# Message passing with gathered rows: the paced fills between gathers are replaced by waits for the progress of two other engines

## The chip, the cores and the metric

The kernel runs on one core of a Trainium2 chip. The metric is device time in microseconds (us), the median of several runs. A core has five engines with instruction queues of their own: TensorE (PE, matrix products), VectorE (DVE), ScalarE (ACT), GpSimd (POOL, which here issues indirect DMAs) and SyncE (SP, which issues plain DMAs). They synchronize by semaphores.

## The reference

A graph with 6250 nodes of 64 features and 200,000 edges, sorted by target `dst`. All in float32.

```python
xn   = (x - mean) * rsqrt(var + 1e-5) * gamma + beta      # per feature, over the nodes
xi, xj = xn[dst], xn[src]
feat = concatenate([xi, xj - xi], axis=-1)                # 200000 x 128
h    = relu(feat @ W1 + b1)                               # hidden 128
msg  = h @ W2 + b2                                        # 64
agg  = segment_max(msg, dst, num_segments=6250)           # 0 where a node has no edge
out  = layernorm(x + relu(agg), axis=-1)
```

## The kernel before

The first matrix product is split in two tables over the nodes: `xn @ (W1a - W1b)` for the target (in `a_dram`, three bf16 parts) and `xn @ W1b` for the source (in `b_dram`, 512 bytes a row). The edges are worked through in NI = 196 steps of 2 x 512 edges. In each step TensorE builds the hidden layer in `ps_h` (L1214 or L1231/L1233 for the source part, L1224 for the target part by a one-hot product), ScalarE applies the relu (L697), TensorE computes the messages (L1199), VectorE a running maximum along the sorted edges (L1002), TensorE transposes it (L1205), ScalarE copies the rows out (L692), and TensorE sums them by node (L1243).

The source part of a step comes in one of three ways:

- Steps 0 to 12 without step 10 ("narrow", NX = 12): GpSimd gathers rows of `x` into `xs` (L501, 92 indirect DMAs, one for 128 edges of one half), and TensorE transposes them and multiplies.
- 28 "picked" steps (10, 17, 24, 30, 37, ... 185, 191, six or seven steps apart): no gather. VectorE builds one-hot tiles of the source node (`oh`, L928), and TensorE multiplies them with the table of nodes (`ps_g`, L1155 and L1162). A picked step needs 49 tiles, which are spread over the steps before it, some seven to a step; from step 190 on there are none.
- The other 156 steps ("wide"): GpSimd gathers rows of `b_dram` into one of NXB = 8 slots of `xb` (L519, 8 indirect DMAs a step, 1248 in all), and TensorE transposes them straight into `ps_h` (L1214).

So the code from a picked step to the next has six or seven steps with 49 tile products, and in it five or six steps with gathers; this text calls it a segment.

GpSimd's queue holds, in this order: some constants, the 92 narrow gathers (once the index table is there), the 1248 wide gathers (once `b_dram` is written), and seven scatters of the last results (L535). Before the first gather of a wide step it waits until the slot is free: for TensorE's count `wide_ps` of the transposition eight wide steps earlier, or, for the first steps, `x_ps`. Behind every gather stands a fill (`space`, L492): a memset of a scratch tile of 128 x 192 floats, and a wait for this memset. It computes nothing; it keeps the gathers apart. TensorE waits in `rows_wide` for the eight gathers of its step.

The order on the other engines is written out by hand, step by step: in step k ScalarE takes the rows of step k-2 (`rows_sb`), then the hidden layer of step k (`hid_sb`); VectorE picks, scans step k-1 (`run_ready`) and builds tiles (`oh_ready`, with a lead given by the list `ahead`). SyncE loads keys, resets and target rows of a window of two steps (`kb`, `rb`, `aw`) four windows ahead.

Of the kernel before, what the change touches and what calls it, by code (L numbers as in the profile page):

```python
# [6 lines left out]
def edge_conv_program(nc, x, src, dst, gamma, beta, W1, b1, W2, b2, out):  # L7
# [13 lines left out]
    P = 128  # L21
    N, C = x.shape
# [11 lines left out]
    NI = -(-E // (2 * WE)) * WI  # L34
    NW = -(-(NI // WI) // WB) * WB
    NI = NW * WI
# [9 lines left out]
    AG = -(-TH // TG)  # L46
    AU = 2 * AG - (TN % 2 if TH % TG == 1 else 0)
# [4 lines left out]
    REST = 8  # L52
    NX = 12
    NXB = 8
    NS = 4
    LB = NW - WB
    GROUPS = [(w, w + WB) for w in range(0, LB, WB)] + [(LB, NW - 2), (NW - 2, NW - 1), (NW - 1, NW)]
# [18 lines left out]
    ahead = [min(total, max(sum(fill[0:k + 1]) + AHEAD if k else 0, min(k, 2) * NOH // 2)) for k in range(NI + 1)]  # L76
    gathered = [k for k in range(NI) if k not in picked]
# [7 lines left out]
    def wide_rows(k):  # L85
        return k in gathered and gathered.index(k) >= NX
# [2 lines left out]
        return (i + NX // 2) % NXB  # L89

    taken = [k for k in range(NI) if not wide_rows(k)]


    def sides(k):
        return 1 if k == 0 else 2
# [14 lines left out]
    with ctx:  # L110
        def sb(name, shape, dt=f32):
            return ctx.enter_context(nc.sbuf_tensor(name, shape, dt))
# [4 lines left out]
        def sem(name):  # L117
            return ctx.enter_context(nc.semaphore(name))
# [65 lines left out]
        col_row = sb("col_row", [1, P], i32)  # L184
        msg = sb("msg", [C1, P])
        acc = sb("acc", [P, C1])
        spacer = sb("spacer", [P, 3 * C])
        nrm = sb("nrm", [P, 5])

        src_tv = src_t[:, :].rearrange("p (h b e) -> p h b e", h=2, b=NB)  # L190
        src_b = src_t[0:PN, 0:2 * GE]
# [22 lines left out]
        step = step_t[0:NW, :, :]  # L214
        sums = step_t[:, :, :].rearrange("p h e -> p (h e)")[0:ROWS, 0:WB * C].rearrange("p (w c) -> p w c", c=C)
        res, cen = part[:, :], part_sq[:, :]
        xblk, cen_sq, yblk = spacer[:, 0:C], spacer[:, C:2 * C], spacer[:, 2 * C:3 * C]
        xt = best[:, 0:TH * PN]
        xt_v = xt.rearrange("p (q e) -> p q e", e=PN)
        fold = best[:, TH * PN:TH * PN + P]  # L220
# [65 lines left out]
        hid_ps, hid_sb = sem("hid_ps"), sem("hid_sb")  # L286
# [2 lines left out]
        acc_ps, added = sem("acc_ps"), sem("added")  # L289
        end_step, end_sq, end_std, xwin_used = sem("end_step"), sem("end_sq"), sem("end_std"), sem("xwin_used")  # L290
        y_ready, y_out, tail_out = sem("y_ready"), sem("y_out"), sem("tail_out")
        spaced = sem("spaced")

        g_in, g_pair_in, g_x_ps, g_x_sb = sem("g_in"), sem("g_pair_in"), sem("g_x_ps"), sem("g_x_sb")
        g_hid_ps, g_hid_sb, g_msg_ps, g_msg = sem("g_hid_ps"), sem("g_hid_sb"), sem("g_msg_ps"), sem("g_msg")
# [181 lines left out]
        def _(pool):  # L477
# [8 lines left out]
            pool.iota(part_col[:, :], pattern=[[0, 1]], base=0, channel_multiplier=1,  # L486
                      allow_small_or_imprecise_dtypes=True).then_inc(consts_ready, 1)

            handshakes = [0]

            def space():
                pool.memset(spacer[:, :], 0.0).then_inc(spaced, 1)  # L492
                handshakes[0] += 1
                pool.wait_ge(spaced, handshakes[0])

            def gather(g):
                k = gathered[g]
                b, q = divmod(k * TG, SB)
                for t in range(TG):
                    for h in range(sides(k)):  # L500
                        pool.indirect_dma_start(xs[:, g, t, h, :], None, x[:, :],  # L501
                                                bass.IndirectOffsetOnAxis(ap=src_ix[:, b, q + t, h:h + 1], axis=0))\
                            .then_inc(rows_in[g], 16)
                        space()

            def gather_wide(i):
                k = gathered[NX + i]
                u = wide_slot(i)
                if i == 0:
                    pool.wait_ge(b_first, 32)  # L510
                    pool.wait_ge(b_out, 32 * (AG - 1))
                if i >= NXB:
                    pool.wait_ge(wide_ps, i - NXB + 1)
                elif i >= NXB - NX // 2:
                    pool.wait_ge(x_ps, 2 * u + 2)
                b, q = divmod(k * TG, SB)
                for t in range(TG):
                    for h in range(2):
                        pool.indirect_dma_start(xb[:, u, t, h, :], None, b_dram[:, :],  # L519
                                                bass.IndirectOffsetOnAxis(ap=src_ix[:, b, q + t, h:h + 1], axis=0))\  # L520
                            .then_inc(wide_in[u], 16)
                        space()

            pool.wait_ge(src_ix_ready, 2)
            for g in range(NX):
# [820 lines left out]
```

## Time and profile before

| | before |
|---|---|
| median of 3 runs | 2068.32 us (2067.57 to 2068.68) |
| profiled execution, its own time | 2069.23 us |
| span of its instructions | 2067.2 us |
| TensorE busy, mean granted clock | 1729.0 us (84%), 0.914 |
| GpSimd busy | 1663.3 us (80%) |
| VectorE, ScalarE busy | 1295.9 us (63%), 874.6 us (42%) |
| DMA | 202.41 MB, mean 98 GB/s |

The profile is of one execution on the chip. Its chain of work starts at the last instruction and goes back, at each step, to what released it or to the instruction before it on its engine; "issue" there is time in which an engine waited for nothing that the profile shows. Groups of instructions are named by line, engine, operation, and the tiles written and read; they give the busy time, the mean length of one, and the idle time of the engine just before them with what ended it. A granted clock of 1 is TensorE's full 2.4 GHz; the other level is 1.2 GHz, and a mean between them is a mixture.

### The profile page before, as it was taken

Reading aid. Unit: us, or ns where it says so; the run is one execution under the profiler, and the core shown is the slowest. Engines: PE = TensorE matmul, PEld = TensorE weight load, DVE = VectorE, ACT = ScalarE, POOL = GpSimd, SP = SyncE. Lnnn points to the kernel's source line nnn. Section 1 sums busy time; section 2 is a strip of 40 time slices with the busy share of each in tenths; the row PEclk is TensorE's granted clock in tenths of the full one; section 3 lists DMA queues with packets and bytes.
Section 4 is the critical chain, followed back from the end, with each engine's and each line's share of the span. In section 5 each row is a group of like instructions: output and inputs, shape, how many; then the busy total and the mean of one; then the engine's idle time right before and its main releaser. Section 6 shows DMA issues by size and latency. Waiting matters only on the chain.

```text
span 2067.2 us, 33322 instructions
## 1 busy us (share of the span) xinstructions
PE 1729.0 (84%) x12305; PEld 915.8 (44%) x12305; DVE 1295.9 (63%) x2070; ACT 874.6 (42%) x968; POOL 1663.3 (80%) x2696
## 2 busy tenths in 40 slices
PE   4599999788988788878988888987978888988884
PEld 3344555444444444444444444444444444444442
DVE  5477877556657567656666565764765665756642
ACT  4455545433444344433443343433434433434341
POOL 7878878888888888888888888888888888888886
PEclk7699999899989899999999999999989999999896
DMA  6633434333333333334333433433334333433231
GB/s 175 219 74 103 105 107 105 92 94 88 96 99 96 91 104 89 97 87 106 91 95 91 105 83 86 116 92 82 103 90 106 88 96 90 104 83 104 77 83 27
DMA packets 132844, 202.41 MB, mean 98 GB/s; under 512 B 74828, under 2 KB 76937, under 8 KB 132648
## 3 DMA queue, kind: packets, MB, share of 16 engines
q0 software_dynamic: 43440, 85.03, 19.6%
q1 hardware_dynamic: 87946, 115.04, 17.6%
q8 instruction: 97, 1.59, 0.3%
q14 instruction: 67, 0.55, 0.1%
q10 hardware_dynamic: 1294, 0.20, 0.1%
HBM read 189.19 MB, written 12.60 MB: 98 GB/s over the span
## 4 chain that ended last, share of the span: by engine, by line
POOL 71%; issue 17%; PE 8%; SPq 2%; DVE 1%; DMA 1%; ACT 1%; ACTq 0%; POOLq 0%; another core or an unknown queue 0%; DVEq 0%
POOL xb L519 55%; POOL spacer L492 16%; PE ps_g L1155 3%; PE ps_g L1162 1%; PE ps_mr L1199 1%; SPq L391 1%; DMA src_t<-in_src 0%; PE ps_h L1233 0%; PE ps_acc L1243 0%; PE ps_mr L1205 0%; PE ps_h L1224 0%; PE ps_h L1214 0%; SPq L365 0%; SPq L350 0%; SPq L377 0%
## 5 line engine op out<-in xcount | busy, mean ns | idle before, releaser
L519 POOL DMA_INDIRECT xb<-b_dram,src_ix x1248 | 1191.9, 955 | 361.0 <-issue 258.9
L928 DVE TENSOR_SCALAR oh<-ps_k 128x1024 bf16<-128x1024 bf16 x1372 | 850.4, 680 | 1.0
L1155 PE MATMUL ps_g<-oh,xtab 128*128 128x512 bf16 x2744 | 627.3, 380 | 0.9 <-issue 0.5
L1002 DVE TENSOR_TENSOR_SCAN runmax<-rb,runmax,ps_mr 128x512 f32<-128x512 bf16 x196 | 250.2, 1277 | 266.0 <-PE ps_mr L1199 240.7
L1155 PEld LDWEIGHTS ps_g<-oh,xtab 128*128 128x128 bf16 x2744 | 253.2, 98 | 351.0 <-issue 71.6
L692 ACT ACTIVATE best<-ps_mr 128x512 f32<-128x512 f32 x196 | 117.0, 597 | 642.3 <-PE ps_mr L1205 368.2
L697 ACT ACTIVATE hid<-ps_h,bias 128x1024 f32<-128x1024 f32 x196 | 218.6, 1116 | 388.2 <-PE ps_h L1224 229.0
L492 POOL MEMSET spacer<- 128x192 f32 x1340 | 366.3, 273 | 1.7
L1214 PE MATMUL ps_h<-ident,xb 128*128 128x128 f32 x1248 | 193.1, 306 | 203.2 <-DMA xb<-b_dram,src_ix 198.6
L981 DVE TENSOR_TENSOR best<-ps_acc,last_key 128x336 f32<-128x336 f32 x196 | 99.3, 507 | 410.2 <-PE ps_mr L1205 218.0
L1162 PE MATMUL ps_g<-oh,xtab 128*64 128x512 bf16 x2744 | 338.0, 386 | 1.1 <-issue 0.7
L1199 PE MATMUL ps_mr<-hid,w 128*64 128x512 f32 x784 | 240.4, 695 | 70.1 <-issue 34.5
L1214 PEld LDWEIGHTS ps_h<-ident,xb 128*128 128x128 f32 x1248 | 162.0, 158 | 215.2 <-issue 205.8
L653 ACT ACTIVATE best<-best,ones 126x1024 bf16<-126x1024 bf16 x196 | 225.5, 1150 | 6.4
L649 ACT ACTIVATE best<-kb,minus_key 126x1024 bf16<-126x1024 bf16 x196 | 223.2, 1139 | 0.0
L1162 PEld LDWEIGHTS ps_g<-oh,xtab 128*64 128x64 bf16 x2744 | 151.7, 112 | 118.0 <-issue 21.7
L1243 PEld LDWEIGHTS ps_acc<-best 128*42 128x42 f32 x3136 | 126.0, 126 | 137.4 <-issue 131.6
L1224 PE MATMUL ps_h<-best,aw 126*128 126x512 bf16 x392 | 134.9, 429 | 1.8 <-ACT best L653 1.0
L1243 PE MATMUL ps_acc<-best 128*42 128x65 f32 x3136 | 132.4, 230 | 1.8 <-DVE best L981 1.1
L1205 PE MATMUL ps_mr<-ident,runmax 128*128 128x128 f32 x784 | 121.1, 278 | 5.3 <-DVE runmax L1002 4.3
L1199 PEld LDWEIGHTS ps_mr<-hid,w 128*64 128x64 f32 x784 | 42.9, 150 | 183.3 <-issue 137.1
L1205 PEld LDWEIGHTS ps_mr<-ident,runmax 128*128 128x128 f32 x784 | 96.4, 142 | 51.3 <-issue 13.8
(182 smaller groups left out, 631.4 us busy)
## 6 DMA issues: line engine op xcount, KB each, us to landing
kb<-keys_dram SPq DMA_DIRECT2D x98, 504.0 KB
rb<-reset_dram SPq DMA_DIRECT2D x98, 256.0 KB
xb<-b_dram,src_ix POOLq DMA_INDIRECT x1248
src_t<-in_src SPq DMA_DIRECT2D x56, 256.0 KB
aw<-a_dram SPq DMA_DIRECT2D x196, 31.5 KB
a_dram<-oh SPq DMA_DIRECT2D x6, 672.0 KB
xwin<-xp_dram SPq DMA_DIRECT2D x196, 10.5 KB
out<-y SPq DMA_DIRECT2D x182, 10.5 KB
```

Of the source, the lines that this page charges most:

```text
L492: pool.memset(spacer[:, :], 0.0).then_inc(spaced, 1)
L519: pool.indirect_dma_start(xb[:, u, t, h, :], None, b_dram[:, :], bass.IndirectOffsetOnAxis(ap=src_ix[:, b, q + t, h:h + 1], axis=0))\
L649: act.activation(onehot[:, k % 2, :, :], kb[0:SR, s, :].rearrange("p (h e) -> p h e", h=2)[:, :, i * GE:(i + 1) * GE], ACT.Abs, bias=minus ...
L653: act.activation(onehot[:, k % 2, :, :], onehot[:, k % 2, :, :], ACT.Relu, bias=ones[0:SR, 0:1], scale=-1.0).then_inc(onehot_ready, 1)
L697: act.activation(hid[:, k % 2, :, :], ps_h[:, :, :], ACT.Relu, bias=bias1[:, :]).then_inc(hid_sb, 1)
L928: dve.tensor_scalar(oh[0:PN, n % NOH, :], node_keys_ps, n % TN + 0.5, None, ALU.is_equal).then_inc(oh_ready, 1)
L1002: dve.tensor_tensor_scan(runmax[:, (k - 1) % 2, :], rb[:, s, i * GE:(i + 1) * GE], ps_mr[:, :], runmax[:, k % 2, GE - 1:GE], ALU.add, ALU. ...
L1155: last = pe.matmul(ps_g[:, h, :], xtab[0:PN, t, 0:2, :].rearrange("p w c -> p (w c)"), oh[0:PN, n % NOH, h * GE:(h + 1) * GE], start=t == ...
L1162: pe.matmul(ps_g[h * C:(h + 1) * C, h, :], xtab[0:PN, n % TN, 2, :], oh[0:PN, n % NOH, h * GE:(h + 1) * GE], start=False, stop=False)
L1199: last = pe.matmul(ps_mr[h * C:(h + 1) * C, :], w2[:, :], hid[:, j % 2, h, :], start=True, stop=True)
L1214: last = pe.matmul(ps_h[:, h, t * P:(t + 1) * P], xb[:, u, t, h, :], ident[:, :], is_transpose=True, start=t == 0, stop=False)
L1243: last = pe.matmul(ps_acc[h * 64:h * 64 + SL, p * C1:(p + 1) * C1], pick[:, j % 2, t * 2 + h, :], rows[:, j % 2, t * 2 + h, :], start=(i = ...
```

## The change

The fills and their semaphore go. Instead a gather waits for the progress of other engines. For the narrow gathers a table (`tables_at`) names twelve places, two gather groups apart at most, and the semaphore value each waits for: work of ScalarE and VectorE on the tables ahead of the loop. For the wide gathers `progress(m)` turns the number m of the gather (0 to 1247) into a step and a quarter: a line that rises evenly from step 13 to step 196, less a lead that falls evenly from 10.5 steps to 5. The four quarters of a step are the rows taken by ScalarE, its hidden layer, VectorE's scan, and VectorE's tiles. Each gather from step 2 on waits for its quarter; many neighbours share one. The first gathers wait for step 2, quarter 2, the last one for step 190, quarter 3. Besides, three scratch tiles that shared the fills' tile (used only in a second path for unsorted input, which doesn't run here) get tiles of their own.

```diff
+    LEAD = (10.5, 5.0)
+    def progress(m):
+        last = 8 * (len(gathered) - NX)
+        step = gathered[NX] + (NI - gathered[NX]) * m / last
+        return divmod(int(4 * (step - LEAD[0] + (LEAD[0] - LEAD[1]) * m / last)), 4)
-        spacer = sb("spacer", [P, 3 * C])
+        xblk = sb("xblk", [P, C])
+        cen_sq = sb("cen_sq", [P, C])
+        yblk = sb("yblk", [P, C])
-            def space():
-                pool.memset(spacer[:, :], 0.0).then_inc(spaced, 1)
-                handshakes[0] += 1
-                pool.wait_ge(spaced, handshakes[0])
+            tables_at = {(3, 2): (weights_ready, 1), (4, 0): (a_lo, 1), (4, 2): (a_lo, 4), (5, 0): (a_lo, 6), (5, 2): (a_lo, 8),
+                         (6, 0): (a_lo, 10), (6, 2): (a_lo, AU), (7, 0): (b_odd, 2), (7, 2): (b_odd, AU - AG),
+                         (8, 0): (flag_ready, 1), (8, 2): (last_r_ready, 1), (9, 0): (last_r_ready, 2)}
             def gather(g):
                 for t in range(TG):
+                    if (g, t) in tables_at:
+                        pool.wait_ge(*tables_at[g, t])
                     for h in range(sides(k)):
                         pool.indirect_dma_start(xs[:, g, t, h, :], None, x[:, :], ...)
-                        space()
             def gather_wide(i):
                 for t in range(TG):
                     for h in range(2):
+                        step, quarter = progress(8 * i + 2 * t + h)
+                        if step >= 2 and quarter == 0:
+                            pool.wait_ge(rows_sb, step - 1)
+                        if step >= 2 and quarter == 1:
+                            pool.wait_ge(hid_sb, step + 1)
+                        if step >= 2 and quarter == 2:
+                            pool.wait_ge(run_ready, step)
+                        if step >= 2 and quarter == 3:
+                            pool.wait_ge(oh_ready, ahead[step])
                         pool.indirect_dma_start(xb[:, u, t, h, :], None, b_dram[:, :], ...)
-                        space()
```

## Rows read from the trace of the kernel before

**Rows 1.** The page: busy times by engine, and the chain that ended last
```profile
PE 1729.0 (84%) x12305; PEld 915.8 (44%) x12305; DVE 1295.9 (63%) x2070; ACT 874.6 (42%) x968; POOL 1663.3 (80%) x2696
...
POOL 71%; issue 17%; PE 8%; SPq 2%; DVE 1%; DMA 1%; ACT 1%; ACTq 0%; POOLq 0%; another core or an unknown queue 0%; DVEq 0%
```

**Rows 2.** The page's groups: busy us, mean ns | idle before, releaser
```profile
L519 POOL DMA_INDIRECT xb<-b_dram,src_ix x1248 | 1191.9, 955 | 361.0 <-issue 258.9
L928 DVE TENSOR_SCALAR oh<-ps_k 128x1024 bf16<-128x1024 bf16 x1372 | 850.4, 680 | 1.0
...
L492 POOL MEMSET spacer<- 128x192 f32 x1340 | 366.3, 273 | 1.7
```

**Rows 3.** Waits of POOL, whole span: us in total, times, longest us
```profile
POOL xb L519 <- PE ps_h L1214: 0.3, 1, 0.3
```

**Rows 4.** Timeline, POOL, mid loop: start, us, line, operation [idle before <-releaser]
```profile
1001.23 0.95 POOL L519 DMA_INDIRECT xb<-b_dram,src_ix  x1 [0.27 <-issue]
1002.18 0.27 POOL L492 MEMSET spacer<- 128x192 f32 x1
1003.71 0.95 POOL L519 DMA_INDIRECT xb<-b_dram,src_ix  x1 [1.25 <-issue]
```

**Rows 5.** Timeline, POOL: the first narrow and the first wide gather
```profile
5.30 1.14 POOL L501 DMA_INDIRECT xb<-in_x,src_ix  x1 [2.70 <-DVE src_ix L782]
...
150.03 0.95 POOL L519 DMA_INDIRECT xb<-b_dram,src_ix  x1 [1.68 <-issue]
```

**Rows 6.** Timeline at the end: last gather, two scatters, the last wide step's transpositions
```profile
2041.95 0.95 POOL L519 DMA_INDIRECT xb<-b_dram,src_ix  x1 [0.27 <-issue]
...
2044.19 1.60 POOL L535 DMA_INDIRECT out<-y,tail_ix  x1 [1.01 <-issue]
...
2045.91 1.97 PE L1214 MATMUL ps_h<-ident,xb 128*128 128x128 f32 x8 [2.96 <-DMA xb<-b_dram,src_ix]
2046.10 1.58 POOL L535 DMA_INDIRECT out<-y,tail_ix  x1 [0.30 <-issue]
```

**Rows 7.** Windows: length, busy PE, PEld, DVE, ACT, POOL, clock, DMA, GB/s
```profile
237.60:295.40 57.80, 56.22 (x432) 30.02 (x434) 44.31 (x69) 29.46 (x32) 46.40 (x76) 1.00 0.33 86
295.40:348.50 53.10, 52.24 (x394) 27.52 (x396) 39.68 (x62) 25.35 (x26) 41.93 (x70) 1.00 0.44 121
...
420.80:497.60 76.80, 59.44 (x432) 31.68 (x432) 42.71 (x66) 29.27 (x30) 62.08 (x101) 0.91 0.34 91
```

**Rows 8.** Timeline, ACT: hidden activations of steps 17, 24, 30, 32, 191, 192, 195
```profile
237.63 1.12 ACT L697 ACTIVATE hid<-ps_h,bias 128x1024 f32<-128x1024 f32 x1 [1.55 <-PE ps_h L1231]
...
295.39 1.12 ACT L697 ACTIVATE hid<-ps_h,bias 128x1024 f32<-128x1024 f32 x1 [1.55 <-PE ps_h L1231]
...
348.52 1.12 ACT L697 ACTIVATE hid<-ps_h,bias 128x1024 f32<-128x1024 f32 x1 [1.55 <-PE ps_h L1231]
...
364.21 1.12 ACT L697 ACTIVATE hid<-ps_h,bias 128x1024 f32<-128x1024 f32 x1 [0.71 <-PE ps_h L1224]
...
2007.12 1.11 ACT L697 ACTIVATE hid<-ps_h,bias 128x1024 f32<-128x1024 f32 x1 [1.44 <-issue]
...
2011.48 1.12 ACT L697 ACTIVATE hid<-ps_h,bias 128x1024 f32<-128x1024 f32 x1 [0.54 <-issue]
...
2048.77 1.11 ACT L697 ACTIVATE hid<-ps_h,bias 128x1024 f32<-128x1024 f32 x1 [6.92 <-PE ps_h L1224]
```

**Rows 9.** Waits of PE from 345 to 2007 us
```profile
PE ps_h L1214 <- DMA xb<-b_dram,src_ix: 188.8, 47, 9.6
```

**Rows 10.** Timeline, DVE ahead of the loop: last copy of the second table, last picks
```profile
65.19 0.68 DVE L867 COPY oh<-ps_mr 128x512 f32<-128x512 f32 x1
...
73.84 1.23 DVE L901 SCALAR_TENSOR_TENSOR best<-step_t,best 98x1024 f32<-98x1024 f32 x1
```

**Rows 11.** Timeline, PE, mid loop: a step's transpositions with no wait
```profile
1006.00 1.04 PE L1214 MATMUL ps_h<-ident,xb 128*128 128x128 f32 x8
```

**Rows 12.** Line 519 alone: duration ns minimum/median/maximum, first and last start
```profile
L519 POOL DMA_INDIRECT xb<-b_dram,src_ix x1248: 952/952/1372, 150.0 to 2042.0; - x179
```

More of the change, by code:

```diff
@@ L216, in edge_conv_program @@
         res, cen = part[:, :], part_sq[:, :]
-        xblk, cen_sq, yblk = spacer[:, 0:C], spacer[:, C:2 * C], spacer[:, 2 * C:3 * C]
         xt = best[:, 0:TH * PN]
@@ L291, in edge_conv_program @@
         y_ready, y_out, tail_out = sem("y_ready"), sem("y_out"), sem("tail_out")
-        spaced = sem("spaced")
         g_in, g_pair_in, g_x_ps, g_x_sb = sem("g_in"), sem("g_pair_in"), sem("g_x_ps"), sem("g_x_sb")
@@ L487, in _ @@
                       allow_small_or_imprecise_dtypes=True).then_inc(consts_ready, 1)
-            handshakes = [0]
-            def space():
-                pool.memset(spacer[:, :], 0.0).then_inc(spaced, 1)
-                handshakes[0] += 1
-                pool.wait_ge(spaced, handshakes[0])
+            tables_at = {(3, 2): (weights_ready, 1), (4, 0): (a_lo, 1), (4, 2): (a_lo, 4), (5, 0): (a_lo, 6), (5, 2): (a_lo, 8),
+                         (6, 0): (a_lo, 10), (6, 2): (a_lo, AU), (7, 0): (b_odd, 2), (7, 2): (b_odd, AU - AG),
+                         (8, 0): (flag_ready, 1), (8, 2): (last_r_ready, 1), (9, 0): (last_r_ready, 2)}
             def gather(g):
```

## The prediction

> **What bounds the kernel now.** I read the page's busy times and its chain first. TensorE is busy 84% of the span and GpSimd 80%, so the busy shares don't decide it; the chain does: 71% of it is GpSimd, and its largest entries are the wide gathers and the memset behind each of them [rows 1]. The list of groups gives the reason. 1248 gathers cost 1191.9 us, 1340 fills 366.3 us, and ahead of the gathers lie 361.0 us of short idle times, most of them put down to "issue", so to GpSimd's own queue [rows 2]. GpSimd's waits confirm that nobody holds it back: in the whole run one wide gather waited 0.3 us for TensorE to free its slot [rows 3]. The timeline shows the beat: gather 0.95, fill 0.27, gap 0.27, together 1.50 us, and now and then a gap of 1.25 [rows 4]; these long gaps, 19 in all, come every 64 gathers. From the first wide gather at 150.03 to the last at 2041.95 [rows 5, 6] there are 1247 beats of 1.517 us in the mean: GpSimd never rests, and the loop runs at its pace.
>
> That TensorE could go faster is seen where it did. Early on, the slots still hold a lead: in the windows from 237.6 us its clock is 1.00 and it is busy 56.2 of 57.8 and 52.2 of 53.1 us; from 420.8 it is busy 59.4 of 76.8 us at a mean clock of 0.91 [rows 7]. Between the hidden activations of step 17 and step 24 lie 57.76 us (seven steps, 49 tile products), between 24 and 30 53.13 us (six steps, 49 tiles) [rows 8]. From 345 to 2007 us TensorE waits 188.8 us for gathers [rows 9].
>
> **The change, part by part.** Unit of the sum: the profiled execution, span 2067.2 us in a run of 2069.23 us, so 2.0 us lie around the span; the median of the runs is 0.9 us lower than this run.
>
> *Fills taken away.* Each gather loses a memset of 0.273 us and the gap of 0.27 us behind it, 0.545 us. What gap comes in their place, the wide gathers can't show, since none follows another directly. Lower bound: a fill starts at the moment its gather ends (1002.18 against 1001.23 + 0.95 [rows 4]), so 0. Nearest row for an indirect DMA right behind another: the scatters at the end, with 0.30 us [rows 6]. Upper bound: these 0.30 and the whole 0.27 that the fill's wait shows now, for a wait in front of every gather, 0.57. I take 0.30, as it is the same kind of instruction without a fill. The long gap adds (1.25 - 0.27)/64 = 0.015. New beat: 0.952 + 0.30 + 0.015 = 1.27 us, between 0.97 and 1.54 (today's).
>
> *Waits put in.* Nearly every wide gather gets one. A wait that is already met should cost little: the gather at 1001.23 is the first of its eight and carries today's slot wait, and has the same gap of 0.27 as the last gather of all, which carries none [rows 4, 6]. Behind a waiting gather only later gathers are queued, and at the very end the seven scatters; who waits for them is TensorE's transposition of that step's rows. By the formula the waits open 1248 gathers between progress 2.5 and 190.75, some 188 steps; at 8.4 us a step (1406.9 us for 167 steps, below) that is 1.27 us a gather, just the new beat, so GpSimd runs along the gate. The last gather opens in step 190, more than four steps before its use in step 195, some 20 us at the pace of the last steps below, for a transfer that takes 4 us (2041.95 to the transposition at 2045.91 [rows 6]). No gather opens less than four steps ahead. The gate starves nobody; at the start the eight slots bind before it.
>
> *Narrow gathers and their table waits.* 92 of them run from 5.30 to shortly before 150 us [rows 5]. Without fills each loses 0.545 - 0.30 = 0.245 us, together 22.5 us, and the first wide gather moves from 150.0 to about 127 us. The new waits follow VectorE's table work, as the copies of the second table (done at 65.9 us) and the last picks (75.1 us) [rows 10]. At 1.27 us each the narrow gathers behind these two, number 56 and number 68, are due at 5.3 + 1.27 x 56 = 76 us and at 92 us: later than what they wait for, so the waits cost nothing. The steps up to 13, which use these rows, don't wait for them today, so nothing is gained there either. The scratch tiles made separate again take no time.
>
> **The sum.** GpSimd: the last gather starts at 127 + 1247 x 1.27 = 1711 us, its rows are there at 1715. TensorE, from step 24 at 295.4 us to step 191: 167 steps, which are 17 segments of seven steps and 8 of six: 17 x 57.76 + 8 x 53.13 = 1406.9, so step 191 comes at 1702.3 instead of 2007.1 [rows 8], 304.8 us earlier. As a cross-check: 188.8 us of that are the waits of [rows 9]; the rest are shorter waits and instructions that ran behind a wait at the lower of the two clock levels (the eight transpositions of a step take 1.04 us at 1006.00 without a wait and 1.97 us at 2045.91 behind one of 2.96 us, as at 2.4 and at 1.2 GHz [rows 6, 11]). The norm work, every 14 steps, lies only partly in the two segments; it costs nothing visible: steps 30 to 32, which carry it, take 15.7 us [rows 8], under two mean steps of 8.4. Last four steps: 4.4 measured from 191 to 192; the 37.3 us from 192 to 195 [rows 8] hold waits for gathers, without which I estimate 4.4, 7 and 10.5: together 26.3. From the last hidden activation at 2048.77 [rows 8] to the end 18.4 us, as now. 1702.3 + 26.3 + 18.4 = 1747.0 span, and 2.0 around it: 1749, or 1748 by the median. Next behind the removed bound is TensorE itself; in a segment at full speed VectorE is busy 44.3 and ScalarE 29.5 of 57.8 us [rows 7].
>
> The rows of step 195 are wanted 2.9 us before its activation (2045.91 against 2048.77), so at 1725.7. GpSimd meets this up to a beat of (1725.7 - 4.0 - 127)/1247 = 1.279 us. My 1.27 is just under it: this is the weak joint of the sum, and it gives way on one side only. Faster gathers bring nothing more, slower ones cost 12.5 us for each 0.01 us.
>
> **Rivals.** (A) The sum: TensorE bounds, 1730 to 1765. (B) GpSimd stays the bound, at a beat over 1.28: span = 127 + 1247 x beat + 25.2 (last gather to the end, 2041.95 to 2067.2). 1.30 gives 1773 + 2 = 1775, 1.36 gives 1850, and the upper end is rival C's time. For it: the gap is read from scatters, and 0.01 us decides. Against it: the gaps of 0 behind gathers. (C) The beat doesn't shorten: the 0.55 us behind a gather is its own aftermath, which the fill only covers. Then nothing moves, 2068. Against it: the scatters follow after 0.30. (D) Slower: an indirect DMA without a pause costs what the scatters cost, 1.58 + 0.30 = 1.88 us. Place: GpSimd's queue, in the whole loop. The first wide gather comes at about 5 + 92 x 1.88 + 5 = 183, and the time is 183 + 1247 x 1.895 + 25 + 2 = 2573. It turns from gain to loss at a beat of about (2041.95 - 127)/1247 = 1.536. Against it: the scatter behind a pause of 1.01 us took 1.60, no less than the one behind 0.30 [rows 6], so their length isn't from crowding. (E) TensorE's clock doesn't hold through an unbroken run: a seven-step segment has 59.4 us of TensorE work at the mean clock of 0.91 against 56.2 at 1.00 [rows 7], 3.2 us more in 25 segments, 1828. Against it: two segments in a row had 1.00. (F) Gathers without fills meet VectorE's tile builds more often and wait for them: builds fill 850.4 of 2067.2 us, 41%, at 0.68 us each [rows 2]; half a build in 41% of the gathers adds 0.14, beat 1.41, 127 + 1758 + 27 = 1912. Against it: gathers have minimum and median 952 ns beside these same builds [rows 12]. The Trainium skill, SBUF — State Buffer, section Who interferes with whom, has a rule by which F could come: GpSimd and a VectorE instruction in certain modes, tensor_scalar among them, exclude each other for a whole instruction. By that rule the gathers would come in two lengths; the row shows nothing of it for these builds, so F gets little.
>
> **How the numbers follow.** A 0.56, B 0.26, C 0.06, D 0.06, E 0.03, F 0.03. The prediction is A's 1748. The range starts at 1732 (A, with a tail some 15 us shorter) and goes to 1850, which takes in B up to a beat of 1.36, the nearer and likelier 0.20 of it, and E; left out are the slower part of B, C, D and F, together 0.21. Faster by over 0.2% (about what a measurement of this kernel can tell from no change): A, B, E and F, 0.88. Same: C, 0.06. Slower: D, 0.06.
>
> **What would show it.** Right: GpSimd's share of the chain falls from 71% to a small part and TensorE's takes its place; gathers stay at 952 ns, about 0.30 us apart where two follow at once; the first wide gather comes near 127 us; segments take 57.8 and 53.1 us at a clock near 1.00 to the end; step 191 comes near 1702; the 188.8 us of waiting for gathers are nearly gone. B shows as waits for gathers that grow toward the end while GpSimd waits for no progress; C as 0.5 us between gathers; D and F as gathers of well over 1 us; E as a clock under 1 without waits. The prediction is wrong if the beat of unfilled gathers is over 1.28 us, or if a wait for ScalarE's or VectorE's progress stands right before a late transposition.

## The result and the profile after

The change makes the kernel slower: 2236.26 us against 2066.99 us beside it (medians of 8 runs each), a ratio of 1.0828, 95% interval 1.0804 to 1.0852. The forecast was 1748 us.

| | before | after |
|---|---|---|
| profiled execution, its own time (span) | 2069.23 us (2067.2) | 2244.31 us (2242.4) |
| TensorE busy, mean granted clock | 1729.0 us, 0.914 | 1777.5 us, 0.915 |
| GpSimd busy | 1663.3 us | 1291.4 us |
| middle distance between the starts of two wide gathers ("beat" below) | 1.497 us | 1.252 us |
| hidden activation of steps 0, 10, 24, 191 | 78.4, 180.8, 295.4, 2007.1 | 104.6, 232.8, 389.1, 2194.7 |
| wait of TensorE's transpositions for gathers, whole span | 198.6 us | none listed |

The chips differ in what the kernel before takes (2063 to 2067 us on some, 2191 to 2204 us on others), so each run below is compared with the kernel before on its own chip, in the same series. Where no interval is given, the kernel was run once, or twice where two times are given.

The page of the kernel after, busy times, chain and groups (columns as in [rows 1] and [rows 2]; line 532 is the wide gather that was line 519, 704 the rows that were 692, 993 the pick of VectorE that was 981):

```profile
PE 1777.5 (79%) x12305; PEld 914.2 (41%) x12305; DVE 1292.7 (58%) x2070; ACT 865.4 (39%) x968; POOL 1291.4 (58%) x1356
...
PE 46%; another core or an unknown queue 28%; ACT 17%; issue 7%; DVE 2%; ACTq 0%; POOLq 0%; DVEq 0%
...
L532 POOL DMA_INDIRECT xb<-b_dram,src_ix x1248 | 1187.7, 952 | 871.7 <-issue 358.1
L993 DVE TENSOR_TENSOR best<-ps_acc,last_key 128x336 f32<-128x336 f32 x196 | 99.3, 507 | 677.7 <-remote 430.5
L704 ACT ACTIVATE best<-ps_mr 128x512 f32<-128x512 f32 x196 | 117.1, 597 | 960.0 <-remote 542.6
```

GpSimd has left the chain (it was 71% [rows 1]), as forecast, and the gathers are as long as before [rows 2]. But TensorE has only 46% of the chain. 28% belongs to nobody: "another core or an unknown queue", though the program runs on one core. The waits of the kernel after (us in total, times, longest) say who stands there:

```profile
ACT best L704 <- remote: 542.6, 86, 9.2
DVE best L993 <- remote: 430.5, 92, 6.8
...
POOL xb L532 <- ACT best L704: 335.2, 116, 9.1
...
PE ps_mr L1211 <- ACT best L704: 220.4, 94, 6.4
...
POOL xb L532 <- PE ps_h L1226: 53.8, 10, 13.2
...
POOL xb L532 <- ACT hid L709: 46.0, 27, 3.1
```

ScalarE's rows (line 704) and VectorE's picks (line 993) both read what TensorE's transposition of the running maximum (line 1217, called the turn here) and its sums have left in PSUM. "remote" means that the profile finds no engine's work that ends where the wait ends. TensorE's next messages (line 1211) and the next gathers wait for these rows in turn. The kernel before has the same two waits, in a view that the prediction did not use:

```profile
ACT best L692 <- remote: 161.1, 33, 7.9
...
DVE best L981 <- remote: 135.1, 35, 6.7
```

One step of the kernel after, from its timeline (start, us, engine, line; weight loads and some lines left out):

```profile
1000.72 0.95 POOL L532 DMA_INDIRECT xb<-b_dram,src_ix  x1 [2.61 <-ACT best L704]
...
1002.02 0.95 POOL L532 DMA_INDIRECT xb<-b_dram,src_ix  x1 [0.35 <-ACT hid L709]
...
1003.27 0.95 POOL L532 DMA_INDIRECT xb<-b_dram,src_ix  x1 [0.30 <-issue]
...
1004.52 0.95 POOL L532 DMA_INDIRECT xb<-b_dram,src_ix  x1 [0.30 <-issue]
...
1005.77 0.94 POOL L532 DMA_INDIRECT xb<-b_dram,src_ix  x1 [0.31 <-issue]
...
1006.54 0.60 PE L1217 MATMUL ps_mr<-ident,runmax 128*128 128x128 f32 x4
...
1006.97 1.04 PE L1226 MATMUL ps_h<-ident,xb 128*128 128x128 f32 x8
1007.02 0.95 POOL L532 DMA_INDIRECT xb<-b_dram,src_ix  x1 [0.30 <-issue]
...
1007.85 0.60 PE L1236 MATMUL ps_h<-best,aw 126*128 126x512 bf16 x2
1009.38 0.60 ACT L704 ACTIVATE best<-ps_mr 128x512 f32<-128x512 f32 x1 [5.42 <-remote]
1009.38 0.51 DVE L993 TENSOR_TENSOR best<-ps_acc,last_key 128x336 f32<-128x336 f32 x1 [3.67 <-remote]
...
1010.03 0.20 PEld L1211 LDWEIGHTS ps_mr<-hid,w 128*64 128x64 f32 x4 [2.08 <-ACT best L704]
...
1010.73 0.95 POOL L532 DMA_INDIRECT xb<-b_dram,src_ix  x1 [2.76 <-ACT best L704]
```

The turn ends at 1006.54 + 0.60 = 1007.14. ScalarE has been idle for 5.42 us and VectorE for 3.67 us, and yet both start at 1009.38, 2.24 us after the turn. The turn itself isn't late: TensorE started the products of line 1236, which stand behind it in its queue, at 1007.85. The trace also records when each semaphore was raised: the turn's at 1009.36, that of the transpositions of line 1226 (ended 1008.01) at 1009.45, that of line 1236 (ended 1008.45) at 1009.50. So three updates of TensorE were held and came out together, 2.3 to 2.5 us after the start of the last gather of a burst of six (1007.02). TensorE, whose loads had stood still for 2.08 us, starts the messages at 1010.03, and the next gathers, which wait for the rows of ScalarE, set out for the next burst at 1010.73.

This isn't an accident of one step. From the end of the turn to the first of its two readers it is over 1 us in 112 of the 196 steps of the kernel after, and in 54 of the kernel before. Summed over all steps these times are 363.7 us after and 153.6 us before; step 191 came 187.6 us later, and 93.7 us of that were lost by step 24. In one segment, from step 17 to step 24, it looks like this (columns as in [rows 7]):

```profile
306.70:389.10 82.40, 64.76 (x432) 32.63 (x434) 44.93 (x70) 29.10 (x33) 45.45 (x48) 0.90 0.31 79
```

The same 432 products took 57.8 us at a clock of 1.00 before [rows 7]. Now TensorE is busy 8.5 us longer, behind its waits at a mean clock of 0.90, and idle 16.1 us longer (17.6 against 1.6).

The start, from GpSimd's timeline of the kernel after:

```profile
48.42 0.95 POOL L506 DMA_INDIRECT xb<-in_x,src_ix  x1 [5.47 <-DVE oh L853]
...
136.40 0.94 POOL L506 DMA_INDIRECT xb<-in_x,src_ix  x1 [0.31 <-issue]
152.46 1.02 POOL L532 DMA_INDIRECT xb<-b_dram,src_ix  x1 [15.11 <-DVE runmax L1014]
```

The work on the tables fell behind: the last copy of the second table ended at 91.1 us instead of 65.9 [rows 10]. Five of the new table waits therefore held the narrow gathers, for 5.47, 2.44, 1.43, 2.54 and 2.10 us. The narrow gathers were done at 137.3 us all the same, but step 0 was 26 us late and step 10 52 us, and the first wide gather waited 15.1 us for VectorE's scan.

### The profile page after: what moved, and what is told of

It reads as the page before. It is cut to its first block, busy times and chain, and to the rows that moved or that the text cites. A ratio compares the mean times of both kernels' runs of the same rounds, so it can differ in the third digit from the quotient of the medians.

```text
span 2242.4 us, 31981 instructions
## 1 busy us (share of the span) xinstructions
PE 1777.5 (79%) x12305; PEld 914.2 (41%) x12305; DVE 1292.7 (58%) x2070; ACT 865.4 (39%) x968; POOL 1291.4 (58%) x1356
## 3 DMA queue, kind: packets, MB, share of 16 engines
q1 hardware_dynamic: 87946, 115.04, 16.1%
## 4 chain that ended last, share of the span: by engine, by line
PE 46%; another core or an unknown queue 28%; ACT 17%; issue 7%; DVE 2%; ACTq 0%; POOLq 0%; DVEq 0%
PE ps_g L1167 17%; PE ps_g L1174 9%; PE ps_mr L1211 6%; ACT hid L709 4%; ACT best L661 4%; ACT best L665 4%; PE ps_mr L1217 3%; ACT best L704 3%; PE ps_h L1226 3%; PE ps_acc L1255 3%; PE ps_h L1243 2%; PE ps_h L1236 2%; ACT best L654 1%; ACT best L700 1%
## 5 line engine op out<-in xcount | busy, mean ns | idle before, releaser
L1167 PE MATMUL ps_g<-oh,xtab 128*128 128x512 bf16 x2744 | 665.7, 392 | 51.8 <-issue 50.8
L1174 PE MATMUL ps_g<-oh,xtab 128*64 128x512 bf16 x2744 | 369.5, 405 | 20.6 <-issue 19.5
L1174 PEld LDWEIGHTS ps_g<-oh,xtab 128*64 128x64 bf16 x2744 | 160.2, 117 | 155.9 <-issue 65.4
L1255 PEld LDWEIGHTS ps_acc<-best 128*42 128x42 f32 x3136 | 132.4, 132 | 140.3 <-issue 125.8
L1226 PE MATMUL ps_h<-ident,xb 128*128 128x128 f32 x1248 | 170.0, 277 | 11.8 <-issue 11.6
L1226 PEld LDWEIGHTS ps_h<-ident,xb 128*128 128x128 f32 x1248 | 144.5, 143 | 15.0 <-issue 14.8
L1255 PE MATMUL ps_acc<-best 128*42 128x65 f32 x3136 | 140.9, 238 | 1.9 <-DVE best L993 1.1
L1236 PE MATMUL ps_h<-best,aw 126*128 126x512 bf16 x392 | 121.4, 388 | 7.6 <-issue 6.2
L506 POOL DMA_INDIRECT xb<-in_x,src_ix x92 | 90.9, 988 | 43.8 <-issue 27.3
## 6 DMA issues: line engine op xcount, KB each, us to landing
xwin<-xp_dram SPq DMA_DIRECT2D x196, 10.5 KB
out<-y SPq DMA_DIRECT2D x182, 10.5 KB
```

The lines of the kernel that those rows point to most:

```text
L1167: last = pe.matmul(ps_g[:, h, :], xtab[0:PN, t, 0:2, :].rearrange("p w c -> p (w c)"), oh[0:PN, n % NOH, h * GE:(h + 1) * GE], start=t == ...
L1174: pe.matmul(ps_g[h * C:(h + 1) * C, h, :], xtab[0:PN, n % TN, 2, :], oh[0:PN, n % NOH, h * GE:(h + 1) * GE], start=False, stop=False)
L1226: last = pe.matmul(ps_h[:, h, t * P:(t + 1) * P], xb[:, u, t, h, :], ident[:, :], is_transpose=True, start=t == 0, stop=False)
L1255: last = pe.matmul(ps_acc[h * 64:h * 64 + SL, p * C1:(p + 1) * C1], pick[:, j % 2, t * 2 + h, :], rows[:, j % 2, t * 2 + h, :], start=(i = ...
```

## The experiments

Two theories stood at the beginning. **Bare gathers**: gathers 0.30 us apart hold back TensorE's semaphore updates; the fill, besides taking time, kept them far enough apart. **Waits**: the new waits tie GpSimd to ScalarE, whose rows wait for TensorE, so that a loop of waits forms, harmful by itself. The first four runs share a chip on which the kernel before took 2204.11 us (one run each).

**No fills and no new waits.** The changed kernel without both (the waits of the other three quarters go in the same way):

```diff
-                    if (g, t) in tables_at:
-                        pool.wait_ge(*tables_at[g, t])
...
-                        if step >= 2 and quarter == 0:
-                            pool.wait_ge(rows_sb, step - 1)
```

> The changed kernel with all its new waits taken out again: no fills and no waits, gathers held by the eight slots alone. Theory 1 (held signals: while gathers follow each other at 1.25 us, TensorE's semaphore updates are delivered late, until GpSimd pauses): slower than before, over 2150 us; step 10 again some 50 us late as the narrow gathers come back to back; updates of TensorE still 1 to 5 us behind the end of its transpositions. Theory 2 (the new waits tie gathers and ScalarE's rows into a loop, the fills have nothing to do with it): about 1750 us, as the prediction's sum had it, since GpSimd needs 127 + 1247 x 1.27 us and TensorE 1747.

Measured: 2446.15 us, a ratio of 1.110. Its waits:

```profile
ACT best L693 <- remote: 787.4, 112, 8.8
...
POOL xb L521 <- PE ps_h L1215: 421.3, 64, 14.6
```

So the missing fills do the harm without the waits, and more of it here than in the change (1.083, on another chip). GpSimd now runs ahead until a slot isn't free, and sends longer bursts: of eight gathers in the middle, against six in the change. The start is worse as well: step 0 came at 180.2 us, against 104.6 in the change, whose table waits stop the narrow gathers now and then.

**Fills and waits.** The changed kernel with a fill of 192 floats behind each gather:

```diff
+                        space()
```

> The changed kernel with the fills put back behind every gather, new waits kept. Theory 1 (held signals): the spacing is as before, so 2060 to 2100 us, and GpSimd rarely waits for progress. Theory 2 (the waits make the loop): 2200 us or more, with long waits of GpSimd for ScalarE's rows.

Measured: 2154.42 us, 0.977, and step 0 was back at 83.9 us. The time is over the forecast of 2060 to 2100, on a chip where the kernel before takes 2204; against that kernel the loss is gone. As this is one run, the kernel was timed again, ten times, on a chip where the kernel before took 2063.2:

> The changed kernel with the fills put back, now timed: 1 to 3% faster than before on the same chip, as the one look gave 2154 against 2204 us. Theory 2 (the waits do harm): slower than before.

Measured: 2062.95 us, ratio 1.0002 (0.9992 to 1.0012). The forecast gain of 1 to 3% isn't there: the waits cost nothing on that chip and bring nothing. Whether they bring 2% on the other kind of chip rests on the one run. The theory of the waits fell with these two and the first.

The two traces are of one kernel on both kinds of chip, and they show how the kinds differ. The first line is from the chip with 2204 us, the second from the chip with 2063:

```profile
ACT best L715 <- remote: 566.8, 85, 12.4
...
ACT best L715 <- remote: 250.8, 47, 9.2
```

At nearly the same beat (1.497 and 1.493) the first reader started over 1 us after the turn in 115 steps on the first chip and in 76 on the second.

**Fills behind the narrow gathers alone.** The change, with `space()` in `gather` but not in `gather_wide`:

> The changed kernel with fills behind the 92 narrow gathers alone; wide gathers as in the change. Theory 1 (held signals): the 52 us by which step 10 comes later than before shrink to under 10, the loop stays as slow as in the change, about 2185 us in all. Theory 2: nothing waits for narrow gathers there, so the start stays as late and the time at 2236 us.

Measured: 2261.19 us, 1.026. Step 0 came back, at 83.3 us, so the late start of the change belongs to the bare narrow gathers. Step 10 did not (230.1 us), although theory 1 had it so: wide gathers begin at 150 us and are bare. From step 24 to step 191 this kernel, with the new waits, took 1819.1 us, and the one without fills and waits 1932.5 us on the same chip. So with bare wide gathers the waits help.

**Every second fill.** The kernel before with

```diff
-                        space()
+                        if h == 1:
+                            space()
```

> The kernel before, with the fill behind every second wide gather instead of every one; no new waits. The mean beat is (1.25 + 1.50)/2 + 0.015 = 1.39 us. Theory 1 with a threshold (up to three gathers in a row leave TensorE's updates prompt, as in the trace of the change): GpSimd's beat sets the end, 150 + 1247 x 1.39 + 27 = 1910 us. Theory 1 without a threshold (any loss of pause holds updates longer): 2067 us or more. Theory 2 and the prediction's sum: 1910 us.

Measured: 2418.18 us, 1.097: beats of 1.25 and 1.50 in turn, and the loss is nearly that of no fills at all (1.110). The 1910 us of the theory with a threshold at three gathers in a row missed: half of the pauses don't bring half of the gain.

The next runs, with the kernel before at 2063.2 us, ask what in the fill counts. The change again, with

> The changed kernel itself, for comparison on the same chip as the next runs. Both theories: about 8% over the kernel before on the same chip.

took 2225.53 us (1.079). **A fill that isn't waited for** (three scratch tiles in turn, and a wait only for the fill two before):

```diff
+                if handshakes[0] >= 3:
+                    pool.wait_ge(spaced, handshakes[0] - 2)
-                pool.memset(spacer[:, :], 0.0).then_inc(spaced, 1)
+                pool.memset(spacer[:, handshakes[0] % 3, :], 0.0).then_inc(spaced, 1)
```

> The kernel before with the same fill behind every gather, but written in turn into three tiles and waiting for the fill two back, which is long done: GpSimd does the same work with hardly a pause; gather to gather about 0.95 + 0.27 + 0.30 = 1.52 us, as before. Theory 1a (TensorE's updates get through in time in which GpSimd issues no gather, whatever it does then): as before on the same chip, within 1%. Theory 1b (they get through only where GpSimd stands still for a semaphore): slower by 3% or more, with a median lag of its updates over 1 us.

Measured: 2372.54 us, 1.150, with a beat of 1.39, not the one expected, since the gap shrank as well:

```profile
1001.12 0.95 POOL L520 DMA_INDIRECT xb<-b_dram,src_ix  x1 [0.17 <-issue]
1002.06 0.28 POOL L494 MEMSET spacer<- 128x192 f32 x1
1002.51 0.95 POOL L520 DMA_INDIRECT xb<-b_dram,src_ix  x1 [0.17 <-issue]
```

**A fill of one float**, `pool.memset(spacer[:, 0:1], 0.0)`, which keeps the wait and takes the length:

> The kernel before with a fill of one column instead of 192: memset about 0.06 to 0.1 us, then its wait as now, so a beat of about 1.3 us. Theory 1a: distance is what counts, and it is nearly that of no fill, so 5% or more slower than before on the same chip. Theory 1b: the stand for the semaphore is still there behind every gather, so no slower than before, and 1790 to 1900 us if the updates come promptly (150 + 1247 x 1.3 + 27 = 1798).

Measured: 2464.38 us, 1.194, beat 1.33, and 658.6 us of "remote" ahead of ScalarE's rows. So a fill without its wait doesn't protect, nor does the wait behind a fill of one float; what both runs have in common is a beat under that of the kernel before.

How long a gather needs can be read from the updates that were held. I took each burst (gathers whose starts lie less than 1.6 us apart), and the time from the start of its last gather to the moment when a held update of TensorE was recorded. If each gather occupies something for longer than the beat, this time grows by the difference with each gather more:

| run | beat | median, burst length | growth for one gather | beat + growth |
|---|---|---|---|---|
| after | 1.252 | 2.15 (5), 2.78 (9) | 0.158 | 1.41 |
| fill of one float | 1.331 | 2.20 (8), 3.14 (16) | 0.118 | 1.45 |
| fill without its wait | 1.391 | 1.91 (8), 2.38 (16) | 0.059 | 1.45 |
| every second fill | 1.375 in the mean | 2.16 (8), 2.83 (16) | 0.084 | 1.46 |

Three beats give the same sum, 1.45 to 1.46; the change's own short bursts, only six of them of nine gathers, give a little less. This is an estimate, and the third theory of the later expectations: **beside its visible 0.95 us a gather occupies a path for some 1.45 us, and an update of TensorE that comes while the path has a backlog waits until it is drained.** ScalarE's and VectorE's updates were prompt (median 0.01 us after the end of the work).

It says that a beat just over 1.45 is enough. **Fills of 160 and 120 floats** (`spacer[:, 0:160]`, `spacer[:, 0:120]`), here on a chip with the kernel before at 2200.0 us:

> The kernel before with a fill of 160 columns instead of 192; beat about 0.952 + 0.246 + 0.27 = 1.468 us. Theory 3 (behind GpSimd's 0.95 us each gather occupies a path of its own for about 1.45 us, and TensorE's updates get through only when that path has no backlog; read from how the release after a burst moves back by 0.06 us a gather at a beat of 1.39, 0.12 at 1.33, 0.20 at 1.25): the beat is still over 1.45, so the loop follows it, 1248 x 0.027 = 34 us less, about 2030 us, 1.6% faster. Rival (every shortening of the pause holds updates longer, there is no threshold): slower than before.

> The same with 120 columns; beat about 1.434 us, just under 1.45. Theory 3: the backlog grows by some 0.015 us a gather in a queue that never stops, so updates are held for long whenever a run of gathers is long: 2150 us or more, worse than before although the beat is 4% shorter. Rival (no threshold, smooth): close to the kernel with 160 columns, within 2% of it.

Measured: 2286.53 us (1.0424, 1.0346 to 1.0502) at a beat of 1.470, and 2404.97 us (1.093) at 1.433. The forecast for 160 missed: on this chip 1.47 isn't enough. The backlog doesn't explain that. In the run of 160 the held updates came 1.77 us after the last gather of eight and 1.88 us after the last of sixteen, so it grows by 0.014 us a gather, to a sum of 1.48, and still the kernel loses 4%. The 1.45 is what a gather takes in a backlog, and not the distance at which all is well; what more is needed the theory doesn't say. **Does the path carry bytes or rows?** Half the bytes of each row, and half the rows, in the kernel without fills and waits:

```diff
-                        pool.indirect_dma_start(xb[:, u, t, h, :], None, b_dram[:, :],
+                        pool.indirect_dma_start(xb[:, u, t, h, 0:C], None, b_dram.rearrange("n (a c) -> (n a) c", c=C),
```

> The kernel without fills and without waits, its wide gathers fetching 256 bytes a row instead of 512 (the right half of each row is not loaded and the rows are other ones, so the sums are not the reference's; the order of work is the same). If the path is occupied by bytes: 1.45 falls to about 0.7 us, no backlog at a beat of 1.25, and the loop runs at GpSimd's or TensorE's pace, 1750 to 1850 us. If by descriptors, by rows or by a fixed cost of a gather: as without fills before, 15% or more over the kernel before, release moving back by about 0.2 us a gather.

```diff
+                        pool.indirect_dma_start(xb[0:64, u, t, h, :], None, b_dram[:, :],
```

> The kernel without fills and without waits, its wide gathers fetching 64 rows of 512 bytes instead of 128 (the other partitions are not loaded, so the sums are not the reference's). If the path is occupied by rows (or bytes): no backlog, and 1750 to 1850 us, less where a gather of 64 rows is shorter on GpSimd too. If a gather has a fixed cost there: 15% or more over the kernel before.

Measured: 2446.71 us (1.112) and 2485.14 us (1.130), no better than with whole gathers (2446.15, 1.110, on another chip of this kind). Halving the rows shortened the gather itself a little, so the beat fell to 1.21:

```profile
1003.66 0.90 POOL L521 DMA_INDIRECT xb<-b_dram,src_ix  x1 [0.30 <-issue]
```

The held updates say it more closely. They came 2.86 us after the start of the last gather of eight with whole gathers, 2.86 us with half the bytes, and 3.12 us with half the rows, where the eight stand closer together. Counted from the first of the eight, with seven beats of 1.249, 1.252 and 1.207, that is 11.60, 11.62 and 11.57 us. So the cost hangs on the gather, not on what it moves. The Trainium skill, DMA: Bandwidth & Descriptors, section Anatomy of one DMA — SWDGE (gpsimd) path, gives a DMA of GpSimd a fixed part of about 2.0 us that scales with nothing; these two runs agree in kind, though the 1.45 us here are an occupation that others meet, not the time until the data is there.

If the distance that is needed is over 1.47 on this kind of chip, the kernel before, at 1.497, may be too close itself. **Fills of 224, 176 and once more 160 floats**, with the kernel before at 2191.27 us:

```diff
-        spacer = sb("spacer", [P, 3 * C])
+        spacer = sb("spacer", [P, 224])
```

> The kernel before with a fill of 224 columns instead of 192; beat about 0.952 + 0.300 + 0.27 = 1.522 us. Theory 3 (a gather occupies a path for 1.45 to 1.49 us): where the chip runs the kernel before at about 2065 us, this one is bound by the longer beat, 1340 x 0.027 = 36 us slower, about 2100; where before takes about 2200 us, its beat of 1.495 lies at the edge, and the longer one is faster than before, 2100 to 2150 us. Rival (no threshold, the time only falls with a longer pause or only rises with it): the same sign on every chip.

> The kernel before with a fill of 176 columns; beat about 1.482 us. Theory 3: on a chip with before at 2065 us between 2045 and 2075 us (0.8% faster at best, as 1248 x 0.0135 = 17 us); on one with before at 2200 us slower than before by 1 to 3%.

> The fill of 160 columns once more, beat 1.468 us, in case this is another chip than the last time. Theory 3: on a chip with before at 2065 us, 2030 to 2060 us if its gathers occupy the path for 1.45 us; on one with before at 2200 us again 3 to 5% slower than before.

Measured: 2100.99 us (0.9591, 0.9524 to 0.9658), 2227.03 us (1.0174, 1.0096 to 1.0252), and for 160 floats 2277.44 us (1.039) in the quicker of two runs and 2323.25 in the other. More work that computes nothing made the kernel 4% faster. The chain of the kernel with the fill of 224, from its page:

```profile
POOL 77%; issue 17%; PE 4%; another core or an unknown queue 1%; ACT 1%; DMA 0%; DVE 0%; POOLq 0%; DVEq 0%
```

GpSimd's pace decides again, the unknown queue has 1%, and so far this is what the kernel before looked like on the other kind of chip [rows 1]. The updates are not prompt here either, but the wait is now hidden behind GpSimd's pace:

```profile
ACT best L692 <- remote: 307.4, 57, 8.6
```

Whether that holds everywhere was asked by the last three runs, with **fills of 224, of 208, and of 224 with the new waits**; the kernel before took 2063.1 us there.

> The kernel before with fills of 224 floats, once more. Theory 3 (beside its visible 0.95 us each gather occupies a path for some 1.45 to 1.5 us, and TensorE's updates wait behind a backlog of it): the beat is 1.52, no backlog on any chip, so this kernel runs at GpSimd's pace on every chip, 150 + 1247 x 1.535 + 27 = 2091 and some 10 us of other waits, 2090 to 2105. That is 4% under the kernel before where that takes 2191 to 2204, and 1.5% over it where that takes 2063 to 2068. Rival (the longer fill helps by itself): 4% under the kernel before on either chip.

> The kernel before with fills of 208 floats instead of 192: beat 0.95 + 0.285 + 0.27 = 1.505. Theory 3: GpSimd's pace alone gives 150 + 1247 x 1.52 + 27 = 2073. Where the kernel before takes 2063 to 2068 it is 0.3 to 0.8% slower than it; where that takes 2191 to 2204, between it and the fill of 224, by the distance of the beats some 2120 to 2160.

> The changed kernel's waits and a fill of 224 floats behind each gather. Theory 3: with no backlog at a beat of 1.52 the waits have nothing to limit and cost nothing, so this is the time of the fill of 224 alone within 0.5%, on either chip. Rival (the waits help by limiting bursts even at this beat): over 1% faster than the fill of 224 alone. Rival (waits cost on their own): over 1% slower.

Measured: 2098.74 us (1.0178, 1.0157 to 1.0198), 2078.7 us (1.0077, 1.0055 to 1.0099) and 2096.67 us (1.0167, 1.0143 to 1.019). All three forecasts held. The fill of 224 takes the same time on both kinds of chip, 2099 and 2101, since at its beat GpSimd's pace decides. The waits of the fill of 224 on the faster kind:

```profile
PE ps_h L1214 <- DMA xb<-b_dram,src_ix: 277.9, 69, 10.5
...
ACT best L692 <- remote: 42.5, 8, 7.3
```

"remote" is down from 161.1 us in the kernel before to 42.5 (it was 307.4 on the other kind of chip), and TensorE waits for gathers instead. The new waits add nothing to this fill.

The runs that differ in one even beat, in its order (middle distance; the first and the last of the right column had 1.249 and 1.524):

| beat, us | what | where before takes 2063 to 2067 | where before takes 2191 to 2204 |
|---|---|---|---|
| 1.25 | no fills, no waits | | 2446 |
| 1.25 | the change | 2236, 2226 | |
| 1.33 | fill of 1 | 2464 | |
| 1.39 | fill of 192, not waited for | 2373 | |
| 1.43 | fill of 120 | | 2405 |
| 1.47 | fill of 160 | | 2287; 2277 and 2323 |
| 1.48 | fill of 176 | | 2227 |
| 1.50 | before, fill of 192 | 2063 to 2067 | 2191 to 2204 |
| 1.51 | fill of 208 | 2079 | |
| 1.52 | fill of 224 | 2099 | 2101 |

Read downwards, the right column falls to its last row. The middle one has its least at 1.50 and rises from there by about GpSimd's pace: 1247 beats, 0.01 us more in each, are 12.5 us. Above that row it doesn't fall in order, as the change has waits that make the harm milder, and the kernels with a fill of 1 and with the fill that isn't waited for have none.

## Why the prediction was wrong

*Bound.* That GpSimd's queue sets the pace of the kernel before, at 1.50 us, holds where it takes 2063 to 2067 us: fills of 208 and 224 make it slower by 15.6 and 35.6 us, and 1247 times the longer beats (1.507 and 1.520 against 1.497) are 12 and 29 us. It was not all of it: in the same trace ScalarE and VectorE waited 161 and 135 us for "remote", in 33 and 35 waits. The prediction took the list of groups and the waits of GpSimd and TensorE, and passed these by.

*Fills taken away.* As time of GpSimd's queue the step was right: gathers of 952 ns in the mean, 0.30 us apart, a beat of 1.252 in the middle. It failed in that it counted the fill as nothing but GpSimd's time. It also let TensorE's updates through. By the estimate above a gather takes about 1.45 us in a backlog, and 0.952 + 0.30 is under that.

*Waits put in.* Right, that waits which are met cost nothing: ratio 1.0002 with the fills. Right too that the gate starves nobody: TensorE's 188.8 us of waits for gathers [rows 9] are gone. But with bare gathers the waits are part of the loop of one step (burst, held turn, late rows, next burst), and they make it milder: 1819.1 us from step 24 to step 191 with them and 1932.5 without, on one chip.

*Narrow gathers.* Their beat of 1.25 was right, and the first wide gather missed its 127 us by 25. The table waits, put at nothing, held the queue for 14.0 us in all, as what they wait for came up to 25 us late; then the first wide gather waited 15.1 us for VectorE's scan, where the prediction had the slots bind first. The bare narrow gathers held up TensorE's work ahead of the loop (step 0 at 104.6 instead of 78.4, and at 83.3 with their fills back). The step asked whether the gathers are late for their waits, and not whether the work that they wait for stays on time.

*The sum.* This is the step that failed: it let TensorE run every segment from step 24 on at full speed, and put nothing down for late signals. Its segments of 57.76 and 53.13 us [rows 8] were read where gathers stood 1.50 apart: rows 7 show a fill for each gather in them (76 instructions of GpSimd in the first). They were carried over to gathers at 1.27. Measured, the first segment took 82.4 us and the second 70.1, as TensorE waited for readers that its own held updates had made late, the 167 steps from 24 to 191 took 1805.6 us, not 1406.9, and step 191 came at 2194.7, not 1702.3. The joint that the prediction called weak, a beat under 1.279, held; the one that broke was not on its list.

*Rivals.* Slower had a chance of 0.06, all of it D's. A to C fell: TensorE didn't bound at 1748, no gathers were waited for, the beat did shorten. D had the sign, by luck, as its mechanism wasn't there: no gather became longer, and GpSimd's queue, its place, has left the chain. It also had its turning point on the wrong side, since what hurt here is a beat under about 1.5, not one over 1.536. E: the clock fell, to 0.90 in the segment above, but behind waits, not in an unbroken run. F: gathers stayed at 952 ns.

What stays open is where inside the chip the updates are held, and why one kind of chip needs a longer distance. The sum of the times from turn to reader isn't the loss either: the kernel with fills and waits has 414.8 us of them on the chip where it took 2154 us, the change 363.7 at 2244 on the other kind. The runs show who is late, after what, for how long, and that the number of gathers matters and their size doesn't. The Trainium skill, VectorE: DVE Perf Modes, section The TRN2 errata — SBUF-src ops pay a fixed extra latency per instruction, warns that semaphore increments at a high rate from one engine can deadlock another, and that dense increments from several engines should be spaced. Here updates of one engine came late and none failed to come, and no run shows that it is the same thing.

## What to carry to other kernels

A pause that computes nothing may protect another engine's signals: before it is taken away, vary its length both ways, since its price and its use show in different places. Look at waits put down to "remote" or to an unknown queue: where an idle engine starts some us after the product that it waits for has ended, and the time at which the semaphore was raised agrees, the signal was late and not the work on either side. A stretch at full speed may be used as a forecast only with the traffic that it was measured with.

## What the runs showed of the hardware

- Indirect DMAs of GpSimd that follow each other at 1.25 to 1.43 us, start to start, hold back TensorE's semaphore updates, and the hold grows with the burst: at a beat of 1.252 the updates came 2.15 us after the start of the last of five gathers and 2.78 us after that of the last of nine. ScalarE's and VectorE's updates stayed prompt, at 0.01 us in the middle. Half the bytes or half the rows in each gather change nothing: eight gathers held the updates for 11.6 us from the start of the first, in all three forms.
- The distance that is enough differs by chip: 1.497 us is nearly enough where the kernel before takes 2063 us, and costs 4% where it takes 2191 us. At 1.52 both kinds agree in time, at 2099 and 2101 us, though not in the waits (42.5 and 307.4 us of "remote" ahead of ScalarE's rows). So the best fill tried is 192 floats on the one kind and 224 on the other. Fills of 120, 160 and 176 were not run on the faster kind, nor the change and the fill of 208 on the slower.
